# First tile of tokens taken alone through layer norm and gate, filler products on ones, and a new order of sums, low ranks and loads

### Which function is being tuned?

```python
hidden_states = (x - mean) / sqrt(var + 1e-5)                 # x: (4, 256, 256)
q = hidden_states @ Wq; k = hidden_states @ Wk; v = hidden_states @ Wv     # 8 heads of 128, 128, 32
gk = log_sigmoid(hidden_states @ Wgk1 @ Wgk2 + bgk2) / 16     # low rank 16, then 1024 columns
def step(S, inp):                                             # chunks of 64 tokens
    bq, bk, bv, bg = inp
    Bc = cumsum(bg, axis=1); eBlast = exp(Bc[:, -1])
    S_new = eBlast * S + einsum(bk * exp(Blast - Bc), bv)
    O_inter = einsum(bq * eBlast, S_new)
    P = einsum(bq * exp(Bc), bk * exp(-Bc))                   # in sub-blocks of 16, lower triangle
    return S_new, O_inter + P.sum(axis=2) * bv
g = hidden_states @ Wg
x = x + silu(layernorm(o + g) * ln_w + ln_b) @ Wo
```

### Which lines change?

Tile 0 goes alone through statistics, root and scaling, then tiles 1 to 3, then tiles 4 to 7; the root is taken by ScalarE (logarithm and exponential) with one Newton step on VectorE, where VectorE alone did three Newton steps. TensorE runs ten products of `ones` by `ones` ahead of the first transposes, and one more behind the first transposes and one behind the first low rank. The first cumulative sums stand ahead of the second low rank, and the split of the gate weights, the stacked low ranks and the second half's layer norm have new places on VectorE. The constants are loaded behind the first tile of tokens, and the key weights ahead of the second half of the tokens. Waits for the weights stand at their first use. The diff, cut to its core:

```diff
 fills = sem("fills")
+filled = sem("filled")
 w_ffn = sem("w_ffn")
...
 sem("xT3_ps")
-for n in ("stat_in3", "agg_in3", "lv_in3", "root_in3"):
+for n in ("stat_in3", "agg_in3", "lv_in3", "root_in3", "stat_in1", "agg_in1", "lv_in1", "root_in1"):
     sem(n)
...
 Y_BANK[NT - 3], O_BANK[NT - 1], U_BANK[NT - 1] = 6, 0, 1
+FIRST = (range(0, 1), range(1, HTT), range(HTT, NT))
...
-    for t in range(HTT):
+    sp.dma_start(X[0][:, 0, :], x_v[:, 0, :]).then_inc(sems["x_in0"], 16)
+    sp.dma_start(cf[:, :], const_f).then_inc(w_const, 16)
+    for t in range(1, HTT):
         sp.dma_start(X[0][:, t, :], x_v[:, t, :]).then_inc(sems[f"x_in{t}"], 16)
-    sp.dma_start(cf[:, :], const_f).then_inc(w_const, 16)
     sp.dma_start(Wg1[:, :, :], chunks(wgk1)).then_inc(w_gate, 16)
...
     sp.dma_start(Wg2[ONE_ROW:ONE_ROW + 1, :], bgk2.rearrange("(a n) -> a n", a=1)).then_inc(w_gate, 16)
+    sp.dma_start(Wk[:, :, :], chunks(wk)).then_inc(w_k, 16)
     sp.dma_start(X[0][:, HTT:, :], x_v[:, HTT:, :]).then_inc(sems[f"x_in{HTT}"], 16)
-    sp.dma_start(Wk[:, :, :], chunks(wk)).then_inc(w_k, 16)
     for part in range(GP):
...
+    def turn_first(i, b0):
+        for t in FIRST[i]:
+            pe.wait_ge(sems["xn_in1"], t + 1)
+            for k in range(KC):
+                last = nc.tensor.transpose(bank[:, b0 + k, (t % HTT) * P:(t % HTT + 1) * P],
+                                           xn[:, t, k * P:(k + 1) * P], ident)
+        last.then_inc(sems["xnT_ps"], 1)
+    def warm(count):
+        for _ in range(count):
+            nc.tensor.matmul(bank[:, 7, 0:P], ones[:, :], ones[:, :], start=True, stop=True)
     def low_rank(i):
...
         b, tok = LOW_PARTS[i]
-        pe.wait_ge(sems["xnT_in"], KC * (2 if i == 2 else 1))
+        pe.wait_ge(sems["xnT_in"], KC * (i + 1))
         if i == 1:
...
+    pe.wait_ge(filled, 1)
+    warm(10)
     pe.wait_ge(w_const, 16)
-    turn(1, 0, 4, "xnT_ps")
+    turn_first(0, 4)
+    warm(1)
     pe.wait_ge(w_gate, 48)
...
     low_rank(0)
+    warm(1)
     gate(0)
-    low_rank(1)
+    turn_first(1, 2)
     pe.wait_ge(w_k, 16)
-    pe.wait_ge(sems["xnT_in"], KC)
     project(0, Wk, 0, "kt_ps")
     project(0, Wk, 1, "kt_ps")
-    pe.wait_ge(w_q, 16)
-    pe.wait_ge(w_vg, 32)
-    pe.wait_ge(w_gla, 48)
+    pe.wait_ge(sems["xnT_in"], 2 * KC)
+    cumsum(0)
+    low_rank(1)
     def project_v(n):
...
             pe.wait_ge(sems["es_in"], n)
+        else:
+            pe.wait_ge(w_vg, 32)
         for k in range(KC):
...
     for n in range(NT - 1):
-        if n == 0:
-            cumsum(n)
         gate(n + 1)
...
             project(n, Wk, 1, "kt_ps")
+        if n == 2:
+            pe.wait_ge(w_gla, 48)
         if n >= 2:
             project_y(n - 2)
+        if n == 0:
+            pe.wait_ge(w_q, 16)
         for hb in range(2):
...
             pe.wait_ge(sems["eb_in"], 1)
-            turn(1, 1, 2, "xnT_ps")
+            turn_first(2, 2)
         turn_keys(n)
...
+    def root_first(i):
+        at = slice(FIRST[i][0] % HTT, FIRST[i][-1] % HTT + 1)
+        act.wait_ge(sems["agg_in1"], i + 1)
+        nc.scalar.activation(na[:, at], mv[:, FIRST[i][0]:FIRST[i][-1] + 1, 1], ACT.Ln,
+                             bias=eps[:, :]).then_inc(sems["lv_in1"], 1)
+        act.wait_ge(sems["lv_in1"], i + 1)
+        nc.scalar.activation(ny[:, at], na[:, at], ACT.Exp, scale=-0.5).then_inc(sems["root_in1"], 1)
+    def turned_first(i, b0):
+        at = slice(FIRST[i][0] * P, (FIRST[i][-1] + 1) * P)
+        act.wait_ge(sems["xnT_ps"], i + 1)
+        for k in range(KC):
+            nc.scalar.activation(xnT[:, k, at], bank[:, b0 + k, FIRST[i][0] % HTT * P:FIRST[i][-1] % HTT * P + P],
+                                 ACT.Copy).then_inc(sems["xnT_in"], 1)
     act.preload_act_table_set("natural_log_exp_and_others")
-    turned("xnT_ps", "xnT_in", 0, 4, xnT)
+    act.wait_ge(fills, 1)
+    root_first(0)
+    turned_first(0, 4)
+    root_first(1)
     act.wait_ge(padded, 3)
...
     decay(0)
-    turned_low(1)
-    act.wait_ge(fills, 1)
+    turned_first(1, 2)
     def decayed(n, sign, done):
...
             turned_y(n - 2)
+        if n == 0:
+            turned_low(1)
         decayed(n, 1.0, "eb_in")
         if n == 0:
+            root_first(2)
             magnitude(1)
...
         if n == 0:
-            turned("xnT_ps", "xnT_in", 1, 2, xnT)
+            turned_first(2, 2)
         if n:
...
-    norm_steps(1, 0, NORM_STEPS)
+    def stats_first(i):
+        for t in FIRST[i]:
+            if t <= HTT:
+                dve.wait_ge(sems[f"x_in{t}"], 16)
+            nc.vector.bn_stats(st6[:, t, :], X[0][:, t, :]).then_inc(sems["stat_in1"], 1)
+    def norm_first(i):
+        at = slice(FIRST[i][0] % HTT, FIRST[i][-1] % HTT + 1)
+        dve.wait_ge(sems["stat_in1"], FIRST[i][-1] + 1)
+        for t in FIRST[i]:
+            last = nc.vector.bn_aggr(mv[:, t, :], st6[:, t, :])
+        last.then_inc(sems["agg_in1"], 1)
+        dve.wait_ge(sems["agg_in1"], i + 1)
+        link(nc.vector.tensor_scalar(nv[:, at], mv[:, FIRST[i][0]:FIRST[i][-1] + 1, 1], LN_EPS, None, ALU.add))
+        dve.wait_ge(sems["root_in1"], i + 1)
+        newton(link, nv[:, at], ny[:, at], na[:, at], 1)
+        for t in FIRST[i]:
+            nc.vector.tensor_scalar(xn[:, t, :], X[0][:, t, :], mv[:, t, 0:1], ny[:, t % HTT:t % HTT + 1],
+                                    ALU.subtract, ALU.mult).then_inc(sems["xn_in1"], 1)
+    nc.vector.memset(eps[:, :], LN_EPS).then_inc(fills, 1)
+    stats_first(0)
+    norm_first(0)
+    stats_first(1)
+    norm_first(1)
     dve.wait_ge(w_gate, 48)
...
         [P, KC, GP, LOW])).then_inc(sems["wg1s_in"], 1)
-    norm_steps(1, 1, NORM_STEPS)
-    dve.wait_ge(w_const, 16)
-    dve.wait_ge(w_stack, 16 * (GP + 3))
-    split_rows(Wg2s[:, :], rawg, resg, off_w).then_inc(sems["wg2s_in"], 1)
-    dve.wait_ge(sems["wg2s_in"], 1)
-    nc.vector.memset(eps[:, :], LN_EPS).then_inc(fills, 1)
+    def stack_weights():
+        dve.wait_ge(w_const, 16)
+        dve.wait_ge(w_stack, 16 * (GP + 3))
+        split_rows(Wg2s[:, :], rawg, resg, off_w).then_inc(sems["wg2s_in"], 1)
+        dve.wait_ge(sems["wg2s_in"], 1)
     log_gate(0)
-    stack_low(1)
-    dve.wait_ge(w_gla, 48)
+    stats_first(2)
     def decay_keys(n, hb):
...
             decay_keys(n, hb)
+        if n == 0:
+            norm_first(2)
+            stack_weights()
         if n >= 2:
...
             weights_below(n - 1)
+        if n == 1:
+            dve.wait_ge(w_gla, 48)
         if n:
...
         if n == 0:
+            stack_low(1)
+        block_sums(n)
+        if n == 0:
             stack_low(2)
-        block_sums(n)
         if n:
...
 def _(gp):
+    nc.gpsimd.memset(ones[:, :], 1.0).then_inc(filled, 1)
     nc.gpsimd.memset(Wg2[:, :], 0.0).then_inc(padded, 1)
...
     nc.gpsimd.memset(asum[:, :], 0.0)
-    nc.gpsimd.memset(ones[:, :], 1.0)
     nc.gpsimd.memset(vbd[:, :, :, :], 0.0).then_inc(padded, 1)
...
     nc.gpsimd.memset(uT[ONE_ROW:ONE_ROW + 1, :], 1.0).then_inc(padded, 1)
```

### Where does the old version spend its time?

The page is one execution under the profiler, slowest core; times in us unless marked ns, Lnnn a source line. Parts: engine busy times, 40 slices in busy tenths (PEclk is TensorE's granted clock), DMA queues, the critical chain, the costliest instruction groups (busy, mean ns, idle before and its releaser), DMA issues.

```text
span 347.9 us, 9138 instructions
## 1 busy us (share of the span) xinstructions
PE 310.3 (89%) x3810; PEld 201.1 (58%) x3810; DVE 247.6 (71%) x586; ACT 174.0 (50%) x322; POOL 44.2 (13%) x67
## 2 busy tenths in 40 slices
PE   0899999999999988999699979989999999866967
PEld 0376788696979776964354545556455334432524
DVE  5954677778777597879959483887898579772271
ACT  1248958574765746564414624436645556341150
POOL 4000301010101100030000228950000000000000
PEclk9999999999999999999879999999999999995899
DMA  6990000000000000000000000000000000000101
GB/s 212 320 336 7 4 2 5 2 2 4 3 4 4 2 2 2 5 3 2 0 0 3 0 0 3 0 4 0 3 2 3 4 1 2 0 0 0 62 0 60
DMA packets 7135, 9.27 MB, mean 27 GB/s; under 512 B 1220, under 2 KB 5956, under 8 KB 7096
## 3 DMA queue, kind: packets, MB, share of 16 engines
q1 hardware_dynamic: 7096, 8.70, 7.6%
HBM read 7.59 MB, written 1.05 MB: 25 GB/s over the span
## 4 chain that ended last, share of the span: by engine, by line
PE 60%; DVE 22%; ACT 10%; issue 5%; DMA 1%; POOL 1%; SPq 0%; DVEq 0%; ACTq 0%; POOLq 0%
PE bank L399 10%; PE bank L556 8%; PE bank L568 7%; PE bank L663 7%; PE bank L645 6%; PE bank L675 3%; PE bank L605 3%; PE bank L431 2%; ACT scratch L832 2%; PE bank L390 2%; PE bank L344 2%; DVE scratch L1307 2%; PE bank L358 2%; DVE region L1315 1%; PE bank L469 1%
## 5 line engine op out<-in xcount | busy, mean ns | idle before, releaser
L556 PE MATMUL bank<-xnT,W 128*128 128x512 f16 (+1 forms) x192 | 45.0, 387 | 5.4 <-DVE xnT L1131 3.7
L1382 DVE TENSOR_REDUCE nmx<-bank 128x4 f32<-128x1024 f32 x32 | 37.6, 1213 | 13.9 <-PE bank L645 13.7
L998 ACT ACTIVATE scratch<-bank 128x512 f32<-128x512 f32 x64 | 33.6, 599 | 24.1 <-PE bank L663 24.1
L568 PE MATMUL bank<-W,region 128*128 128x256 f16 x192 | 29.9, 310 | 7.7 <-DVE region L1315 6.1
L556 PEld LDWEIGHTS bank<-xnT,W 128*128 128x128 f16 (+1 forms) x192 | 18.3, 101 | 29.8 <-issue 7.7
L923 ACT ACTIVATE scratch<-bank 128x512 f32<-128x512 f32 (+1 forms) x24 | 14.3, 595 | 40.3 <-PE bank L556 40.3
L399 PE MATMUL bank<-xnT,Wq 128*128 128x128 f32 x256 | 31.8, 279 | 2.0 <-DVE scratch L1223 2.0
L399 PEld LDWEIGHTS bank<-xnT,Wk 128*128 128x128 f32 x256 | 31.0, 196 | 3.1 <-ACT scratch L859 1.8
L399 PE MATMUL bank<-xnT,Wk 128*128 128x128 f32 x256 | 32.1, 280 | 0.7 <-ACT scratch L859 0.7
L663 PE MATMUL bank<-region 32*128 32x512 f32 x128 | 31.7, 631 | 0.8 <-ACT region L972 0.8
L399 PEld LDWEIGHTS bank<-xnT,Wq 128*128 128x128 f32 x256 | 30.0, 192 | 4.0 <-DVE scratch L1223 3.5
(11 more groups left out here) (152 smaller groups left out, 532.3 us busy)
## 6 DMA issues: line engine op xcount, KB each, us to landing
Wk<-in_wk SPq DMA_DIRECT2D x1, 1024.0 KB, 6.7
Wq<-in_wq SPq DMA_DIRECT2D x1, 1024.0 KB, 7.0
out<-Xe SPq DMA_DIRECT2D x8, 128.0 KB, 1.7
region<-in_w1t SPq DMA_DIRECT2D x1, 704.0 KB, 8.6
region<-in_w2t SPq DMA_DIRECT2D x1, 704.0 KB, 9.8
region<-in_w3t SPq DMA_DIRECT2D x1, 640.0 KB, 10.5
Xe<-in_x SPq DMA_DIRECT2D x4, 128.0 KB, 2.2
Xe<-in_x SPq DMA_DIRECT2D x1, 512.0 KB, 3.8
```

What stands on the lines that cost most here:

```text
L556: last = nc.tensor.matmul(bank[0:r, up_bank(g) + j, :], w[:, k, m * P:m * P + r], xp[:, k, c * HT:(c + 1) * HT], start=(k == 0 and part == ...
L568: last = nc.tensor.matmul(bank[:, 6 + t % 2, 0:D], hp[0:r, m, t * P:(t + 1) * P], W3[0:r, m, :], start=(m == 0 and part == 0), stop=(m == ...
L998: nc.scalar.activation(prob[:, u % SLOTS, s % 2, :], bank[:, SCORE_BANKS[s], :], ACT.Exp, scale=HD ** -0.5).then_inc(sems["prob_in"], 1)
L1382: nc.vector.tensor_reduce(to[:, 2 * pair:2 * pair + 2, half, :], bank[:, b0:b0 + 2, :].rearrange("p j (i k) -> p j i k", i=2), AX_X, ALU.m ...
```

### What were the times without the change?

| | |
|---|---|
| time, median of 3 runs | 349.39 us (348.49 to 350.19) |
| the profiled execution's own time | 349.65 us |
| its span | 347.9 us |
| TensorE products busy | 310.3 us, 89% |
| VectorE busy | 247.6 us, 71% |
| ScalarE busy | 174.0 us, 50% |
| chain that ended last, by engine | TensorE 60%, VectorE 22%, ScalarE 10%, issue 5%, DMA 1% |

### What was expected?

The prediction took a chain of dependences to bound the start and a nearly full TensorE the rest after the first state update. It took the 3.2 us gained there off the total: 349.4 - 3.2 = 346.2 us, range 343.0 to 348.8.

### What happened to the run time?

Faster: a run takes 0.77% less time than it did.

| | before | changed |
|---|---|---|
| time, median | 348.94 us (348.45 to 350.19, 4 runs) | 346.08 us (345.68 to 346.51, 4 runs) |
| the profiled execution's own time and span | 349.65 and 347.9 us | 345.86 and 343.4 us |

The ratio is 0.9923, 95% interval 0.9900 to 0.9947: the changed kernel is 2.86 us faster.

A forecast was written before the change was run, and what follows sets the result against it.

The forecast's parts named there:

- the early start of one tile: Kernel start: one tile normalised by about 5 us, ten products on ones meanwhile, so the first gate starts earlier.
- The first gate near 7 us, lasting 2 to 4 us: Kernel start: first gate near 7 us instead of 12.85, its length depending on whether filler raises TensorE's speed.
- The cumulative sums near 17 us: Kernel start, after keys of 4.44 us: first cumulative sums at about 17 us, some 6.5 us earlier than 23.59.
- VectorE then holds the third low-rank product: VectorE's queue after the first decayed keys: third low rank starts near 31.5 us instead of 34.86, gaining 3.4 us.
- From the third low rank to the first state update the same work as before: Same work, stack and block sums exchanged: first state update at about 38 us instead of 41.13.
- The lead of 3.2 us at the first state update kept to the end: After the first state update TensorE is nearly full, so the 3.2 us gained are kept to the end.
- The danger that the forecast named: Opening: TensorE stays slow, VectorE's queue holds the third low rank until about 36 us; 351 us. Slower by over 0.5%: 0.07.

### Why the time came out as forecast, and what carried it

The main cause of the gain is TensorE's clock: the filler products alone bring all of it. The forecast was 346.2 us, the measured time 346.08 us. But the forecast counted on the early start of one tile alone, and let the filler products decide only whether one gate takes 2 or 4 us. That step failed. With products on ones alone added to the old kernel (22, where the change has 12), and all else as it was, the kernel took 346.07 us against 348.78. With all of the change but the filler it took 348.31 us, which is not told from 348.78 (ratio 0.9974, interval 0.9932 to 1.0016). The early tile is not without effect: between runs with the same mean granted clock, 0.980, that kernel took 347.19 to 347.36 us and the old one 348.00 to 348.81, about 1.4 us more. But the filler alone took 345.54 and 345.66 us at that clock, and the whole change with its 346.08 us gained nothing over the filler alone.

Step by step:

- The first gate near 7 us, lasting 2 to 4 us: held. It ran at 7.58 us and took 1.98 us, as against 12.85 and 3.78 us. In the old kernel TensorE first worked at 8.21 us, with gaps, and its products took up to about twice their later time until some 20 us. With the filler it works from 0.99 us, and by the first gate it is at full speed. The Trainium skill says in "TensorE: Matmul & The Clock Gate", Part 1: The HAM clock gate, that the engine's default state is 1.2 GHz and that activity releases 2.4 GHz; the two durations of the same gate, 3.78 and 1.98 us, agree.
- The cumulative sums near 17 us: mis-sized. They came at 14.20 us. The key weights were there when TensorE reached them, the keys took 3.74 us at full clock instead of the 4.44 us of the old trace, and the sums waited only 0.26 us for the gate. From there the forecast took 2.5 us to the end of the first decayed keys (17 to 19.5 us). They took 3.6 us (14.20 to 17.76), so of 2.8 us that the sums came early 1.8 were left.
- VectorE then holds the third low-rank product, which serves the second half of the tokens, with the second half's layer norm, the split of the gate weights, the second gate and the stacked low rank: this held, about 1.8 to 2.1 us early throughout (29.68 us forecast as 31.5). With the stacked low rank moved ahead of the split, and nothing else, the kernel took 342.22 us. So this order cost 3.9 us of what the early tile could give, the fallen clock of the next step included.
- From the third low rank to the first state update the same work as before: this failed too. It took 37.67 - 29.68 = 8.0 us where it had taken 41.13 - 34.86 = 6.3, because TensorE stood idle for 3.08 us ahead of that low rank, the granted clock fell (0.64 over 30 to 34 us), and the low rank took 3.53 us instead of 1.96. With ten filler products put into that wait the low rank took 1.93 us and the kernel 344.08 us. The same page of the Trainium skill, under "HAM oscillation — how this bites in real kernels", tells of waits that bring the half clock back for the work behind them; this wait and that run agree.
- The lead of 3.2 us at the first state update kept to the end: held. It was 3.5 us there and 3.6 us at 208 us, and the medians give 2.86 us. The two profiled runs end 4.5 us apart, because near 316 us the first 48 products of a ternary block took 7.67 us after the change (granted clock 0.78 there) and 8.67 before (0.68); that the change makes this difference is not shown.
- The danger that the forecast named, filler that leaves TensorE slow and a third low rank at about 36 us, did not come. Even without any filler that low rank began at 33.48 us, in one of the slowest runs.

That the forecast came out right is in part luck, because two errors nearly cancelled: VectorE's chain ended 1.8 us earlier than counted, and the work behind it lasted 1.7 us longer. It also could not see that the two parts of the change don't add. With the filler alone the third low rank ended at 33.3 us, with the whole change at 33.2 us. The early tile brings the cumulative sums another 5.9 us forward (14.2 against 20.1), and by the end of that low rank VectorE's new order and the fallen clock have given all of it back.

What stays open: without the filler the runs fell into three groups, near 347.3, 349.3 and 351.2 us. Their mean granted clocks were 0.980, 0.975 and 0.966, and the old kernel's runs order the same way (348.00 to 348.81 us at 0.980, 350.41 and 351.34 at 0.976, 353.37 at 0.966). So the groups go with the clock. Where in the run it differed is not shown, since only one run, one of the longest, was profiled; there the low clock lasted through most of 34 to 40 us (0.54). The DMA order and the place of the cumulative sums were not tried by themselves, nor was the number of filler products.

### What carries over to other kernels?

When a kernel opens with an engine-bound chain and TensorE has nothing to do at first, price the clock of the whole opening, not of one product: here products on ones alone, put where TensorE mostly stood idle, brought 2.7 us, as much as the whole change. When work is started earlier, follow the lead from engine to engine to the first place where it shrinks; 9.4 us at the cumulative sums were 3.5 us at the state update, mostly because a 4 us job that nobody needed yet stood ahead of a 2 us job that TensorE was waiting for; with the two exchanged 7.5 us were left. A new idle stretch on TensorE can cost twice, as here: the wait of 3.08 us, and 1.6 us more for the work behind it.

### What did the runs show of the hardware?

- The profile's clock column can mislead at the start of an execution. Over 8 to 20 us of the kernel before it reads 1.00, yet the gate there took 3.78 us and the same gate later 1.98. The trace's first clock record comes only at about 20.7 us before and 5.6 us after the change, at full level (at 15.7 us with the change without filler, at 3.9 us with filler alone); ahead of it, go by durations of equal products. The row of the kernel before (start:end, length, busy us and count of PE, PEld, DVE, ACT and POOL, then PEclk):

```profile
8.00:20.00 12.00, 10.10 (x24) 5.23 (x25) 10.28 (x35) 4.63 (x7) 0.00 (x0) 1.00 0.96 319
```

- Filler ahead of the first transposes delayed nothing: in the old kernel 36 records of products on ones (two for each) took 5.67 us, all of it ahead of the first transposes, which still started at 8.21 us.
- The mean granted clock of a run, which counts the time ahead of the first record as full, tells the groups of run times apart. The change without its filler took 347.19 to 347.36 us at 0.980, 349.26 to 349.37 at 0.975 and 351.16 to 351.26 at 0.966 (ten runs). With filler at the start and in the wait it stayed between 343.47 and 344.76 us (0.980 and 0.975), but in four runs only.
